# New orders of the steps in five stretches of a two-layer graph network kernel

### What does this kernel compute?

```python
h = jnp.maximum(_layernorm(x), 0.0)                 # x: (128, 64, 768), adj: (128, 64, 64), float32
for l in range(2):
    u_left = einsum('bih,bjh->bij', h, h @ W_left[l].T) / sqrt(768)      # "m_left"
    u_right = einsum('bih,bjh->bij', h, h @ W_right[l].T) / sqrt(768)
    u = u_left * triu(adj, 0) + u_right * swapaxes(triu(adj, 1), 1, 2)
    e = exp(u) * adj
    ctx = (e / (e.sum(2, keepdims=True) + 1e-10)) @ (h @ W_lin[l].T + b_lin[l])
    h = relu(layer_norm(ctx, ln_a[l], ln_b[l]))      # unbiased std, + 1e-3
return x + h
```

### Which lines change?

Before, the three middle stretches shared one list for the first half of the stretch (`H_STEPS`) and had a list each for the second. After, each of the five stretches has one list of its own, and steps of the two halves can mix. No operation, operand, buffer or semaphore count is changed. The order of the products (`HP`) and of the projections (`M`) among themselves stays; loads, splits, evictions and the other TensorE steps (`S`, `C`) move between them. The lists of `first` = 1, 2 and 3 are cut below.

```diff
@@ -92,57 +92,61 @@
 FIRST_STEPS = """
-    V.0 X.0.1 X.1.1 VS.0 N.0.1 N.1.1 X.2.1 P.0 P.1 V.1 VS.1 N.2.1 X.3.1 WL.0 VD.2 M.0.0.2 N.3.1 M.1.0.2 VS.2 P.2 P.3
-    V.2 A VD.3 M.0.2.4 VD.4 V.3 WT.0 WL.1 WB.0 VS.3 VD.5 X.0.2 M.1.2.4 VS.4 V.4 WBL.0 M.2.0.4 V.5 WL.2 VD.6 VS.5
-    N.0.2 VD.7 X.1.2 M.3.0.4 N.1.2 WA.0 WT.1 XL.2.2 VS.6 V.6 XL.3.2 VS.7 WCL.0 V.7 WC.0 S.0 M.4.0.4 VD.8 M.5.0.4
-    VD.9 R.0 R.1 V.8 WB.1 WBL.1 VS.8 WA.1 SA.0 V.9 S.1 SY.0 M.6.0.4 WC.1 VS.9 X.2.2 WCL.1 VD.10 SX.0 VD.11 M.7.0.4
-    R.2 V.10 VD.12 VS.10 X.3.2 S.2 R.3 VS.11 V.11 M.8.0.4 SL.0 N.2.2 WT.2 WB.2 VD.13 N.3.2 WBL.2 M.9.0.4 V.12 SY.1
-    SX.1 RL.0 RL.1 VS.12 V.13 RL.2 S.3 WA.2 VD.14 M.10.0.4 SA.1 WC.2 RL.3 VS.13 V.14 VD.15 WCL.2 M.11.0.4 VD.16
-    VS.14 SL.1 S.4 VL
+    V.0 X.0.1 N.0.1 VS.0 X.1.1 N.1.1 X.2.1 X.3.1 P.0 P.1 V.1 VS.1 VS.2 M.0.0.2 N.2.1 N.3.1 VD.2 WL.0 X.0.2 X.1.2 P.2
+    P.3 VD.3 WL.1 V.2 M.1.0.2 M.0.2.4 VD.4 N.0.2 N.1.2 A VS.3 M.1.2.4 V.3 V.4 M.2.0.4 S.0 WT.0 WBL.0 VS.5 WA.0 XL.3.2
+    VS.4 VS.6 VD.5 VD.6 SA.0 WB.0 V.5 VD.7 VS.8 VS.9 M.3.0.4 WCL.0 R.0 R.1 V.6 WC.0 M.4.0.4 VD.8 M.5.0.4 V.7 VD.9 SY.0
+    WB.1 XL.2.2 VS.7 V.8 SL.0 WT.1 WBL.1 VD.10 WA.1 S.1 S.2 M.6.0.4 V.9 SX.0 M.7.0.4 V.10 WL.2 VD.11 WC.1 X.2.2 X.3.2
+    M.8.0.4 V.11 VD.12 N.2.2 N.3.2 VS.10 WCL.1 VS.11 SA.1 R.2 R.3 RL.0 V.12 VS.12 SL.1 SY.1 VS.13 M.9.0.4 WT.2 WBL.2
+    WB.2 SX.1 VD.13 RL.1 WA.2 RL.3 S.3 M.10.0.4 VD.14 M.11.0.4 WC.2 V.13 V.14 VD.15 RL.2 VL WCL.2 S.4 VD.16 VS.14
 """
-H_STEPS = """
-    UC.0 HP.0.2 HK.0.5 TX.0.1 TX.1.1 HP.0.5 UC.1 S.5 U.0 HP.0.1 HP.0.3 T.0 HP.1.2 HK.0.1 HK.0.6 HP.0.6 EX HH.0.11
-    U.1 HA.0.d+b HP.1.4 HA.0.c+b EM HA.0.t+b HK.1.4 HL.0.11 TX.3.1 HP.0.7 adj HH.0.12 HL.0.12 EP HL.0.22 HH.0.22
-    TX.2.1 SA.0 ET TL.0 HK.1.5 HP.1.5 HP.0.4 T.3 TL.3 TL.1 HK.1.1 HA.1.d+b T.1 HP.1.1 TL.2 T.2 HL.0.21 SL.0 HH.0.21
-    C.0 HL.1.11 HA.1.c+b HK.1.6 HH.1.11 SA.1 HA.1.t+b HH.1.12 SY.0 HH.1.22 HA.1.e+b HP.1.6 HP.1.3 HL.1.12 HL.1.22
-    HP.1.7 SX.0 HL.1.21 HH.1.21
+PLAIN_STEPS = """
+    UC.0 TX.0.1 U.0 HA.0.d+b S.5 U.1 EM HK.0.5 HP.0.2 UC.1 HK.0.1 HA.0.c+b HA.0.t+b HK.0.6 HP.0.5 HP.0.1 HP.0.3 HP.1.2
+    TX.1.1 T.0 HL.0.11 EX HL.0.12 EP HL.0.22 TL.0 TX.3.1 HA.1.d+b HH.0.11 HH.0.12 HK.1.4 HH.0.22 HK.1.5 HK.1.1 ET
+    TX.2.1 TL.3 TL.1 TL.2 HP.0.6 HP.1.4 T.3 T.1 T.2 HK.1.6 HL.0.21 SA.0 HP.0.7 HL.1.11 HP.1.5 HH.0.21 HH.1.11 HH.1.12
+    HH.1.22 HP.0.4 HH.1.21 HA.1.c+b HA.1.t+b HA.1.e+b SA.1 HP.1.1 HP.1.6 HL.1.12 HL.1.22 C.0 HP.1.3 HL.1.21 adj HP.1.7
+    CE.0 VS.3 M.0.0.4 CE.1 V.3 V.4 VD.5 VS.4 CP.0 CP.1 C.1 M.1.0.4 VS.6 VS.7 F.0 F.1 FA.0 SL.0 M.2.0.4 VS.8 S.0 VD.6
+    VS.5 V.5 VD.7 M.3.0.4 C.2 V.6 V.7 SY.0 VD.8 M.4.0.4 M.5.0.4 CE.2 F.2 S.1 SX.0 VD.9 V.8 V.9 CP.2 RL.1 M.6.0.4 VD.10
+    VS.9 VS.10 S.2 VS.11 C.3 FA.1 FA.2 VD.11 CP.3 V.10 M.7.0.4 SY.1 CE.3 SX.1 VD.12 M.8.0.4 VS.12 SL.1 V.11 VD.13 S.3
+    F.3 V.12 FA.3 VS.13 M.9.0.4 RL.0 RL.3 VD.14 V.13 M.10.0.4 M.11.0.4 VD.15 V.14 VD.16 VS.14 A RL.2 S.4
 """
...
+CHANGE_STEPS = """
+    UC.0 HK.0.5 WL.0 SA.0 U.0 SL.0 HP.0.2 HK.0.1 S.5 TX.1.1 HA.0.d+b U.1 SA.1 EM HA.0.c+b TX.0.1 UC.1 HP.0.5 HP.0.1
+    HL.0.11 HL.0.12 TX.3.1 EX CP.0 HA.0.t+b HK.0.6 HH.0.11 HH.0.12 EP HP.0.3 HP.1.2 T.0 T.3 HK.1.4 TL.0 TL.3 SL.1
+    HP.0.6 VS.6 HP.1.4 HP.0.7 ET HH.0.22 T.1 HP.1.5 HP.0.4 HP.1.1 HL.0.22 HK.1.5 HK.1.1 TL.1 T.2 TX.2.1 HA.1.d+b CP.1
+    WA.0 VS.7 C.0 SY.0 TL.2 HP.1.6 HK.1.6 SX.0 HH.0.21 WA.1 HP.1.3 HH.1.11 HH.1.12 HH.1.22 HL.0.21 HL.1.11 HA.1.c+b
+    HP.1.7 HA.1.t+b HA.1.e+b HH.1.21 HL.1.12 HL.1.22 WL.1 HL.1.21 M.0.0.4 VS.8 CE.0 V.3 V.4 SY.1 VS.3 VS.4 VS.9 VD.5
+    M.1.0.4 CE.1 VD.6 SX.1 adj C.1 VS.5 V.5 F.0 M.2.0.4 V.6 WT.0 FA.0 WBL.0 VS.10 CP.2 CP.3 M.3.0.4 F.1 S.0 WB.0 VD.7
+    V.7 C.2 M.4.0.4 WC.0 WT.1 WCL.0 WBL.1 RL.0 S.1 VD.8 M.5.0.4 WB.1 VD.9 FA.1 V.8 CE.2 CE.3 WCL.1 WC.1 VD.10 V.9
+    M.6.0.4 C.3 WL.2 M.7.0.4 A F.2 RL.1 S.2 VD.11 V.10 VD.12 VS.11 V.11 F.3 RL.3 M.8.0.4 M.9.0.4 S.3 WT.2 FA.2 V.12
+    VD.13 VS.12 FA.3 WB.2 WBL.2 WCL.2 RL.2 VD.14 WA.2 M.10.0.4 WC.2 V.13 V.14 M.11.0.4 VS.13 VD.15 S.4 VS.14
 """
...
-M_STEPS_CHANGE = """
-    CE.0 V.3 M.0.0.4 CP.0 VD.5 SY.1 SX.1 VS.3 C.1 WL.0 CE.1 M.1.0.4 V.4 SL.1 VD.6 VS.4 WT.0 WBL.0 WL.1 WB.0 M.2.0.4
-    V.5 WA.0 VS.5 F.0 M.3.0.4 C.2 WT.1 VD.7 S.0 V.6 WC.0 WCL.0 M.4.0.4 FA.0 VD.8 VS.6 VS.7 V.7 CP.1 WB.1 WBL.1 V.8
-    VS.8 F.1 WA.1 M.5.0.4 FA.1 RL.0 S.1 VD.9 CE.2 M.6.0.4 VS.9 C.3 VD.10 V.9 WCL.1 VS.10 CP.2 WC.1 WL.2 VD.11 RL.1
-    M.7.0.4 F.2 V.10 CE.3 VD.12 S.2 FA.2 V.11 M.8.0.4 CP.3 V.12 WT.2 WBL.2 WB.2 VS.11 VD.13 VS.12 M.9.0.4 VD.14 F.3
-    RL.2 S.3 WCL.2 WA.2 V.13 M.10.0.4 WC.2 M.11.0.4 RL.3 FA.3 VS.13 A VS.14 S.4 V.14 VD.15
+NEXT_STEPS = """
+    UC.0 U.0 UC.1 HP.0.2 TX.1.1 U.1 HK.0.5 HK.0.1 EM EX HA.0.d+b S.5 FA.1 HP.0.5 HP.0.1 V.12 HP.0.3 HK.0.6 SA.0 SL.0
+    HA.0.c+b CP.0 HP.1.2 HK.1.4 VD.4 HP.0.6 VD.13 VS.14 TX.0.1 HP.1.4 HP.0.7 HP.1.5 HA.0.t+b EP HH.0.11 HH.0.12 HH.0.22
+    HL.0.11 HL.0.12 T.0 TX.3.1 TL.0 HL.0.22 ET HP.0.4 HP.1.1 T.3 HK.1.5 T.1 HK.1.1 HA.1.d+b HK.1.6 V.13 TX.2.1 C.0
+    VS.12 HP.1.6 T.2 HP.1.3 TL.3 TL.1 TL.2 SA.1 HL.0.21 HL.1.11 HA.1.c+b VD.15 HA.1.t+b HH.0.21 HP.1.7 HH.1.11 CP.1
...
+LAST_STEPS = """
...
@@ -151,9 +155,8 @@
 def regions(groups):
 
     assert groups == 4
-    h_steps = steps_of(H_STEPS)
-    return [(-1, steps_of(FIRST_STEPS)), (0, h_steps + steps_of(M_STEPS_PLAIN)),
-            (1, h_steps + steps_of(M_STEPS_CHANGE)), (2, h_steps + steps_of(M_STEPS_NEXT)), (3, steps_of(LAST_STEPS))]
+    return [(-1, steps_of(FIRST_STEPS)), (0, steps_of(PLAIN_STEPS)), (1, steps_of(CHANGE_STEPS)),
+            (2, steps_of(NEXT_STEPS)), (3, steps_of(LAST_STEPS))]
```

More of the change, by code:

```diff
@@ L111 @@
-"""
[L114 to L118, removed]
-"""
-M_STEPS_CHANGE = """
-    CE.0 V.3 M.0.0.4 CP.0 VD.5 SY.1 SX.1 VS.3 C.1 WL.0 CE.1 M.1.0.4 V.4 SL.1 VD.6 VS.4 WT.0 WBL.0 WL.1 WB.0 M.2.0.4
-    V.5 WA.0 VS.5 F.0 M.3.0.4 C.2 WT.1 VD.7 S.0 V.6 WC.0 WCL.0 M.4.0.4 FA.0 VD.8 VS.6 VS.7 V.7 CP.1 WB.1 WBL.1 V.8
-    VS.8 F.1 WA.1 M.5.0.4 FA.1 RL.0 S.1 VD.9 CE.2 M.6.0.4 VS.9 C.3 VD.10 V.9 WCL.1 VS.10 CP.2 WC.1 WL.2 VD.11 RL.1
-    M.7.0.4 F.2 V.10 CE.3 VD.12 S.2 FA.2 V.11 M.8.0.4 CP.3 V.12 WT.2 WBL.2 WB.2 VS.11 VD.13 VS.12 M.9.0.4 VD.14 F.3
-    RL.2 S.3 WCL.2 WA.2 V.13 M.10.0.4 WC.2 M.11.0.4 RL.3 FA.3 VS.13 A VS.14 S.4 V.14 VD.15
@@ new lines @@
+"""
+NEXT_STEPS = """
[3 more added lines that the diff above has]
+    VS.12 HP.1.6 T.2 HP.1.3 TL.3 TL.1 TL.2 SA.1 HL.0.21 HL.1.11 HA.1.c+b VD.15 HA.1.t+b HH.0.21 HP.1.7 HH.1.11 CP.1
+    HH.1.12 HH.1.22 VD.12 HA.1.e+b HL.1.12 HL.1.22 FA.0 HH.1.21 RES.0 SY.0 SX.0 HL.1.21 M.0.0.4 M.1.0.4 C.1 CE.0 V.3
+    V.4 VS.3 VD.14 VS.4 M.2.0.4 RES.1 VS.6 VS.8 VD.5 CE.1 M.3.0.4 V.5 VS.9 VS.10 FA.2 VS.5 VD.6 VD.7 V.6 S.0 C.2 F.0
+    S.1 M.4.0.4 CE.2 adj A M.5.0.4 CP.2 CP.3 VS.7 F.1 V.7 V.14 C.3 VD.8 V.8 M.6.0.4 VD.16 VD.9 M.7.0.4 VD.10 S.2 V.9
+    V.10 CE.3 VD.11 M.8.0.4 M.9.0.4 S.3 V.11 VS.11 F.2 F.3 M.10.0.4 M.11.0.4 SL.1 VS.13 SY.1 FA.3 SX.1 S.4
@@ L134 @@
 """
 LAST_STEPS = """
[L138 to L142, removed]
+    HP.0.2 U.0 UC.0 HK.0.5 UC.1 S.5 FA.0 HK.0.1 EX HP.0.5 HP.0.1 HP.0.3 HP.1.2 HP.0.6 HH.0.11 HP.1.4 HK.0.6 FA.2 CP.0
@@ L143 @@
+    CP.1 U.1 HP.0.7 HP.1.5 HP.0.4 EM HA.0.d+b HL.0.11 HH.0.12 HP.1.1 RES.3 HA.0.c+b EP HL.0.12 RES.2 HK.1.4 HH.0.22
+    HA.0.t+b HL.0.22 HH.0.21 FA.3 ET HK.1.5 HK.1.1 HL.0.21 HH.1.11 HA.1.d+b CE.0 CE.1 FN.0 F.0 HK.1.6 F.1 HL.1.11
+    HH.1.12 HH.1.22 HH.1.21 FN.1 HA.1.c+b HA.1.t+b HA.1.e+b C.0 HL.1.12 HL.1.22 HL.1.21 CE.2 CE.3 C.1 FA.1 F.2 FR.0
+    FR.1 F.3 HP.1.6 HP.1.3 HP.1.7 C.2 C.3 CP.2 CP.3
 """
```

### Where does the old version spend its time?

How to read it: one execution, slowest core, us unless ns; L and a number is a source line. 1 busy time by engine, 2 the same in 40 slices (tenths; PEclk the granted TensorE clock), 3 DMA queues, 4 the chain that set the end, 5 groups by cost and what they waited for, 6 DMA issues and landing times.

```text
span 430.2 us, 4999 instructions; the slowest of 8 cores (420.2 to 430.2 us)
## 1 busy us (share of the span) xinstructions
PE 357.8 (83%) x1727; PEld 311.2 (72%) x1727; DVE 313.8 (73%) x513; ACT 169.3 (39%) x277; POOL 175.3 (41%) x135
## 2 busy tenths in 40 slices
PE   3886886979599999999998879789599959999920
PEld 1775765769598778889977658579598858899910
DVE  2658779987378955547999987686577883926797
ACT  2724433645164342344733523245434312114640
POOL 3412266960057451310585773560076531400162
PEclk9896996989979999999999889999889979999975
DMA  7986963478900055766038447746404451320023
GB/s 192 221 153 110 175 177 73 112 146 147 111 2 28 24 157 135 174 150 118 0 68 143 121 113 144 144 115 144 77 0 124 147 169 38 110 75 5 10 73 146
DMA packets 127960, 46.99 MB, mean 109 GB/s; under 512 B 85440, under 2 KB 122816, under 8 KB 127936
## 3 DMA queue, kind: packets, MB, share of 16 engines
q1 hardware_dynamic: 90480, 28.45, 31.4%
q10 hardware_dynamic: 37456, 18.22, 17.0%
HBM read 38.01 MB, written 8.13 MB: 107 GB/s over the span
## 4 chain that ended last, share of the span: by engine, by line
PE 29%; DVE 26%; DMA 19%; SPq 10%; issue 7%; ACT 5%; POOL 2%; ACTq 0%; DVEq 0%; POOLq 0%
PE pm L778 9%; SPq L501 9%; DMA side<-in_L_gnn_W_right_dram 8%; PE pu L902 7%; PE pm L902 6%; DMA side<-in_L_gnn_W_left_dram 5%; DMA rows<-in_L_gnn_W_lin_dram 4%; DVE hl L1117 4%; DVE wl L1117 3%; DVE wr L1117 2%; DVE side L1327 2%; PE pc L902 2%; DVE col L1331 2%; DVE gt L1117 2%; ACT wr L1009 2%
## 5 line engine op out<-in xcount | busy, mean ns | idle before, releaser
L778 PE MATMUL pm<-ht,wr 128*128 128x512 f32 x828 | 204.0, 404 | 22.1 <-DVE gt L1117 22.0
L778 PEld LDWEIGHTS pm<-ht,wr 128*128 128x128 f32 x828 | 160.0, 196 | 59.4 <-DVE gt L1117 26.2
L689 POOL TENSOR_TENSOR rows<-rows 128x384 f32<-128x384 f32 x44 | 53.2, 1227 | 81.8 <-DVE ht L1117 72.0
L720 POOL TENSOR_TENSOR wr<-side,wr 128x768 fp32r<-128x768 f32 x24 | 47.6, 1983 | 52.6 <-ACT wr L1009 52.3
L1009 ACT CAST wr<-side 128x768 fp32r<-128x768 f32 x40 | 33.4, 834 | 66.6 <-DMA side<-in_L_gnn_W_right_dram 26.0
L1117 DVE TENSOR_TENSOR gt<-pm,gt 128x512 fp32r<-128x512 f32 x48 | 32.4, 684 | 32.9 <-ACT gt L1018 32.8
L1018 ACT CAST gt<-pm 128x512 fp32r<-128x512 f32 x48 | 27.6, 581 | 38.5 <-PE pm L778 33.4
L709 POOL TENSOR_TENSOR col<-col,powers 128x1 f32<-128x1 f32 x16 | 13.0, 815 | 71.4 <-ACT col L1092 37.1
L739 POOL TENSOR_TENSOR hs<-rows,hs 128x768 fp32r<-128x768 f32 x16 | 34.2, 2158 | 4.3 <-ACT hs L977 4.3
L902 PE MATMUL pu<-wl,hs 128*128 128x384 f32 x144 | 29.4, 362 | 0.0
L902 PE MATMUL pm<-wl,hs 128*128 128x384 f32 x144 | 28.3, 340 | 0.8 <-ACT side L1045 0.8
(11 more groups left out here) (134 smaller groups left out, 497.3 us busy)
## 6 DMA issues: line engine op xcount, KB each, us to landing
side<-in_L_gnn_W_left_dram ACTq DMA_DIRECT2D x19, 384.0 KB, 5.3
side<-in_L_gnn_W_right_dram ACTq DMA_DIRECT2D x19, 384.0 KB, 5.1
side<-in_x_dram SPq DMA_DIRECT2D x13, 384.0 KB, 4.4
h_dram<-side SPq DMA_DIRECT2D x12, 384.0 KB, 4.8
rows<-h_dram SPq DMA_DIRECT2D x48, 96.0 KB, 5.4
rows<-in_L_gnn_W_lin_dram SPq DMA_DIRECT2D x40, 96.0 KB, 5.1
rows<-in_L_gnn_W_right_dram ACTq DMA_DIRECT2D x4, 384.0 KB, 4.1
out_dram<-side SPq DMA_DIRECT2D x4, 384.0 KB, 3.1
```

What stands on the lines that cost most here:

```text
L689: return nc.gpsimd.tensor_tensor(dst, a, b, op).then_inc(made, 1)
L720: nc.gpsimd.tensor_tensor(slot[:, LO], raw_side(n), slot[:, HI].bitcast(F32), ALU.subtract).then_inc(v_split, 1)
L778: last = nc.tensor.matmul(pm[:, k % M_BANKS, t0 * P:t1 * P], wr[:, k % RING, a, kc, :], ht[:, kc, t0:t1, b, :], start=(kc == 0 and n == 0) ...
```

### What were the times without the change?

| what | before |
|---|---|
| median of 3 timed runs | 422.4 us (421.49 to 422.4) |
| span of the profiled execution, slowest core (core 0) | 430.2 us |
| spans of all 8 cores in it | 420.2 to 430.2 us |
| TensorE (PE) busy | 357.8 us, 83% |
| VectorE (DVE) busy | 313.8 us, 73% |
| ScalarE (ACT) / GpSimd (POOL) busy | 169.3 / 175.3 us |
| mean granted TensorE clock, core 0 | 0.922 |
| DMA traffic | 46.99 MB, mean 109 GB/s |

### Did it help?

Change in run time: -6.2%.

The kernel after takes 397.64 us (median of 4 runs, 393.6 to 400.03) against 422.4 us: ratio 0.9376, 95% interval 0.9324 to 0.9428, so 24.8 us less. The forecast was 414 us, range 406 to 424.

The account below looks back on a forecast made before the run. The prediction took TensorE to bound the kernel's middle, with gains only from its idle time. Gains of 13 us less 4.5 us of new waits gave 8.5 us off: 414 us, range 406 to 424.

Parts of the forecast that it names:

- waits before projections: TensorE's 22.0 us before projections with late eviction or side: about a quarter, 5.5 us, should be freed.
- waits before first context products: 13.7 us before the first context product of two stretches: 3.5 us off in `first` = 2, 4 in `first` = 0.
- Nothing is removed, so busy time stays: TensorE, busy 357.8 of 430.2 us, keeps that busy time; a change of order can win only from its idle time.
- VectorE's 73%: VectorE's busy share, in the slower case (0.20): three new stops of 3 to 5 us each give about 428 us.
- The wait for et in `first` = 2: First context product waited 4.9 us for et's low part; loading tile 3 first and splitting et earlier saves some 3.5 us.
- The wait in `first` = 0: Of 5.6 us, 4 go: et's transfers come right behind the exponential, and one more W_lin product (1.6 us) fills the wait.
- New waits: S.2 before M.6 in `first` = -1, two later context products and loads bunched in new places cost 4.5 us.
- The one named for the start: In `first` = -1, S.2 now stands before M.6 and waits for the eviction just made; part of the 4.5 us.

### Why was the prediction wrong: right in sign, a third of the size?

Words used below: the traces of all cores are cut at the first product with W_lin of each stretch and at the first projection behind it, into a product part (W_lin products, attention) and a projection part (12 projections, scores, contexts) for each middle stretch `first` = 0, 1, 2, with a start and an end; lengths are medians of eight cores (the longer of the two middle ones). A collision is a VectorE operation with all operands in SBUF that runs beside a large GpSimd operation and takes longer than the shortest of its kind.

**The measured cause.** The kernel went from 422.4 to 397.64 us because the new lists take away two kinds of lost time. (1) Waits in and behind the stretch `first` = 1, where W_lin of layer 2 is loaded: with the new list of that stretch alone the kernel took 416.78 us against 428.32 us (ratio 0.9755, 0.967 to 0.9841), and it took off 9.5 us of the 9.6 in its projection part and 6.4 us of the 6.3 in the product part behind. With GpSimd's large operations made small in both kernels, 5.3 us of the former and 7.6 us of the latter were left, so these are not collisions and, by elimination, waits of order and loads; the other 4.3 us of the projection part can be collisions. (2) Collisions: with GpSimd's large operations made small, the old lists' projection parts of `first` = 0 and 2 went from 60.5 and 64.9 us to 57.2 and 57.2 us, which is what the new lists reach (57.2 and 57.2). The two parts of (1) make 15.9 and those of (2) 11.0 of the 35.7 us that the traced executions differ by. Of the remaining 8.8 us, 4.8 stood at the start, which went from 93.6 us (91.0 to 95.0 in the other runs with its old list) to 87.9 us with the old list too once GpSimd's large operations were small (new list: 88.8, and 87.5 us with them small); this points to collisions, but the start's list was not changed alone. The 2.1 us in the products of `first` = 0, 1.7 at the end and 0.2 were not isolated. Which of the two kinds is the larger is not shown: the 4.3 us and the start decide it.

The forecast's terms beside what the slowest cores' traces lost (core 0 before, 430.2 us; core 1 after, 391.8 us). These differ by more than the timed medians, so the terms are to be compared with each other and not with 24.8 us:

| us taken off | forecast | traces |
|---|---|---|
| TensorE's busy time | 0 | 10.1 |
| waits before projections | 5.5 | 14.8 |
| waits before first context products | 7.5 | 13.4 |
| context products that wait for an eviction by VectorE | 0 | 5.6 |
| all other waits of TensorE | -4.5 | -8.5 |
| behind the last matmul | 0 | 3.0 |
| sum | 8.5 | 38.4 |

Two steps failed above all: that busy time stays, and that a quarter of the waits before projections goes.

**"Nothing is removed, so busy time stays"** failed on two engines.

- *VectorE.* Its busy time fell from 315.7 to 279.9 us on core 2. The prediction took VectorE's 73% for a fixed load and looked only for the place of its steps. The trace had the sign: a 128x768 operation took 2.54 us beside GpSimd and 1.01 us without, a 128x1 one 1.83 and 0.15 us. One step of GpSimd, for which nobody waited, moved to the end of the list of `first` = 2 took the whole kernel to 0.9932 (0.9897 to 0.9967) of its time, and TensorE's wait behind VectorE from 4.36 to 1.10 us. Such a wait, of a context product for VectorE's eviction of an earlier one, stood in the kernel before for 7.4 us on core 0 and in the kernel after for 1.8 us; the forecast had no term for it. The Trainium skill, SBUF — State Buffer, section SBUF: two separate sides, says that an operation of VectorE with two SBUF inputs and one of GpSimd that reads SBUF exclude each other for a whole instruction, and whichever starts first keeps the ports. The trace agrees: operations with all operands in SBUF took 3.1 times their shortest time beside large GpSimd operations, those that read PSUM 1.01 times.
- *TensorE.* Its busy time fell from 355.1 to 345.3 us (medians of 8 cores): the clock. On core 2 TensorE was busy for 28.4 us at a granted clock of 0.50 before and for 9.6 us after; half of the difference, 9.4 us, is what its busy time fell by (353.5 to 344.2 us). The rest of the time the granted clock was 1.00. One such stretch of the kernel before: TensorE stood still on core 0 from 63.0 to 68.4 us; in the 3.6 us behind it the granted clock was 0.50, the lower of its two levels (1.2 GHz), and 36 matmuls took 10.72 us, where 36 at full clock took 8.35 us. The timeline and the busy table (us; PE, PEld, DVE, ACT, POOL busy; granted clock) of core 0:

```profile
68.43 10.72 PE L778 MATMUL pm<-ht,wr 128*128 128x512 f32 x36 [5.58 <-DVE gt L1117]
```

```profile
68.40:72.00 3.60, 3.57 (x8) 2.82 (x9) 3.52 (x9) 2.46 (x5) 1.20 (x1) 0.50 0.71 162
```

  That wait so cost 2.4 us more than itself. The Trainium skill, TensorE: Matmul & The Clock Gate, section Part 1: The HAM clock gate, says that the throttled state is the default and activity lifts it; the row agrees (0.50 behind the standstill, 1.00 at 42.6 to 50.8 us). A sum of waits alone leaves this out: 9.8 of 36.8 us here (27.0 us idle, 9.8 us busy).

**The waits before projections: 5.5 of 22.0 us were taken off.** They fell to 7.2 us on the slowest core, so by 14.8 us. "A quarter" was not derived from anything, and it was laid to the row sums and loads of `first` = 1 and to a looser mixture of steps. In `first` = 1 only 6.5 of the 22.0 us stood, of which 5.1 went. 13.7 us stood in the start, the two longest waits among them, and 7.8 of these went (5.9 us left):

```profile
35.97 5.84 PE L778 MATMUL pm<-ht,wr 128*128 128x512 f32 x18 [5.69 <-DVE gt L1117]
```

The last 1.8 us stood in the projection part of `first` = 0. It and that of `first` = 2 have no idle time left at all on core 2 (57.17 of 57.17 us and 57.20 of 57.20 us busy).

**The wait for et in `first` = 2: 3.5 of 4.9 us.** The size was right and low (4.9 to 0.3 us). The reason was half right: the steps named (with a transfer moved up beside them) do it in part, from 32.1 to 28.2 us, but the new list of the stretch *before*, with the split of et behind both transposes as in the old list, gave 25.7 us. So the tiles of h that are loaded in time are enough; moving the split is not needed. That the size fitted is in part luck.

**The wait in `first` = 0: 4 of 5.6 us.** The prediction read 13.7 us before the first context product of two stretches. Of the row's 8.8 us, 3.1 stood in the last stretch, before a later context product, so it is 10.5 us in these two. And the 5.6 us was read from one core. It stood on core 0, where ScalarE's longest wait for the transfer of the exponentials was 7.6 us; on the other seven cores it was 2.5 to 4.5 us. Core 2 lost 1.02 us there, and the median idle time of that part was 1.2 us. The move of that transfer, together with that of the split, changed nothing in this part (27.3 us).

**New waits, 4.5 us.** The one named for the start was small: a score product that now stands right behind another waited 0.45 us on core 1:

```profile
53.22 1.23 PE L874 MATMUL pu<-gt,ht 128*128 128x256 f32 x8 [0.45 <-DVE gt L1120]
```

Others came. The waits of TensorE outside the rows above rose from 13.9 to 22.4 us on the slowest cores, among them 3.1 us before scores at the end of the start, behind a split of W_lin. The term was too small by 4.0 us, and in no part did idle time grow, as larger waits went from the same parts.

**What stays open.** Which steps of the list of `first` = 1 make its 9.5 us. VectorE's collisions there cost it 16.2 us of busy time on core 2 before and 3.8 us after, but with them removed the old list still took 71.6 us against 66.3 us (a test whose fillers lengthened GpSimd's work by 5.6 us). Beginning to issue the last load of W_lin 3.3 us earlier brought its data no earlier and moved nothing (73.3 us), the layer norm of tile 1 moved ahead gave 2.4 us (71.0 us) in the part and nothing that can be told in the whole kernel (ratio 0.9986, 0.9945 to 1.0027), both together 1.9 us (71.5 us). No single gate was found, and the 9.5 us came with the whole list only. For the last load and the layer norm, a freed step ran into the next. The start's list was not changed alone.

### What carries over to other kernels?

Before a schedule is changed or judged, compare the mean time of each elementwise operation with its shortest: where it is well above, look for a GpSimd operation beside it, and move that beside operations that read PSUM or one operand, even if nothing waits for it. Cut the trace of every core at points that all versions have, and compare medians of the pieces: a wait on the slowest core (5.6 us here, with 1.2 us idle in the median) can be of that core in that run alone. Where engines walk one list in order, a stretch's own idle time may be made by the list before it, and moving one gate of a chain tends to give little.

### What was not expected of the hardware?

- A 128x1 operation of VectorE took 1.83 us beside GpSimd's 128x768 subtraction and 0.15 us without, 12 times as long; the 128x768 one beside it 2.5 times.
- To begin the issues of a load earlier did not mean earlier data: SyncE's eight issues of W_lin took 11.9 us in place of 8.2 us when they began 3.3 us earlier, right behind four issues for a tile of h (2.4 us behind them before), and the data were used at the same time (60.7 and 60.6 us after the start of the part).
